# An LSTM step on one core: the low part of h from a scan over both tanhs

## The edit

The whole h leaves the path to the low part. The tanh of the cell is taken twice, into PSUM and again into SBUF. The low part comes from one scan over 16 numbers (1, times tanh c, times 1 + tanh o, minus the high part, times 8192), which needs the high part and the second tanh. The high and low part lie in one strip of 36 float16 numbers that also holds the scan's constants. The whole h is made on its own, for the output alone. The cell's scan takes its factors from PSUM, where the tanh of i is now written. TensorE has one product of i fewer between the high part and f's last four (nine instead of ten); that product is done later.

```diff
-        h_parts = sb("h_parts", [P, M, 2, B], F16)
+        low_by = sb("low_by", [P, N, 4])
+        h_all = sb("h_all", [P, 36], F16)
-        scan_in = sb("scan_in", [P, N, 3, 2])
+        scan_plus = sb("scan_plus", [P, N, 3])
...
+        scan_by = c_bank[:, N * 3:N * 6]
+        scan_i = scan_by[:, 1::3]
+        h_low_out = h_all[:, 0:N * 4]
+        h_minus = h_all[:, 19:19 + N * 4]
+        h_parts = h_all[:].rearrange("p (s x) -> p s x", s=2)[:, :, 3:18:4].rearrange("p s (m b) -> p s m b", m=M)
...
-                pe.wait_ge(h_hi_done, t + 1)
+                pe.wait_ge(h_hi_done, 2 * (t + 1))
                 low_weights(f_ps, F)
                 low_weights(g_ps, G)
-                high_part(i_ps, w_hi, I, halves=range(1))
+                high_part(i_ps, w_hi, I, last=1)
                 pe.wait_ge(h_lo_done, t + 1)
                 both_parts(f_ps, F).then_inc(f_done, 1)
                 both_parts(g_ps, G).then_inc(g_done, 1)
-                high_part(i_ps, w_hi, I, halves=range(1, M))
+                high_part(i_ps, w_hi, I, first=1)
...
                 act.activation(tanh_c, cell, ACT.Tanh, scale=0.5).then_inc(tanh_c_done, 1)
+                act.activation(low_by[:, :, 1], cell, ACT.Tanh, scale=0.5).then_inc(tanh_c_again, 1)
...
             def new_cell(t):
                 dve.wait_ge(cell_in_done, 2 * (t + 1))
-                dve.tensor_tensor_scan(scan_out, scan_by, scan_plus, 0.0, ALU.mult, ALU.add).then_inc(c_done, 1)
+                dve.tensor_tensor_scan(scan_out, scan_by, scan_plus[:].rearrange("p n e -> p (n e)"), 0.0, ALU.mult, ALU.add).then_inc(c_done, 1)
             def open_o(t):
                 dve.wait_ge(tanh_o_done, t + 1)
-                dve.tensor_scalar(o_gate[:], tanh_o[:], 1.0, H_LOW, ALU.add, ALU.mult).then_inc(o_gate_done, 1)
+                dve.tensor_scalar(low_by[:, :, 2], o_tanh, 1.0, None, ALU.add).then_inc(h_hi_done, 1)
...
             def h_whole(u, t):
-                dve.wait_ge(o_gate_done, t + 1)
-                dve.tensor_tensor(h_ring[:, (u + LAG) % U].rearrange("p m b -> p (m b)"), o_flat, tanh_c, ALU.mult)\
-                   .then_inc(h_done, 1)
-            def h_low(u, t):
-                dve.wait_ge(h_done, t + 1)
-                dve.scalar_tensor_tensor(out=h_parts[:, :, 0], in0=h_parts[:, :, 1], scalar=-H_LOW,
-                                         in1=h_ring[:, (u + LAG) % U], op0=ALU.mult, op1=ALU.add).then_inc(h_lo_done, 1)
+                dve.wait_ge(tanh_c_again, t + 1)
+                dve.scalar_tensor_tensor(out=h_ring[:, (u + LAG) % U].rearrange("p m b -> p (m b)"), in0=o_tanh, scalar=1.0,
+                                         in1=tanh_c, op0=ALU.add, op1=ALU.mult).then_inc(h_done, 1)
+            def h_low(t):
+                dve.wait_ge(h_hi_done, 2 * (t + 1))
+                dve.tensor_tensor_scan(h_low_out, low_flat, h_minus, 0.0, ALU.mult, ALU.subtract).then_inc(h_lo_done, 1)
```

More of the change, by code:

```diff
@@ L79, in lstm_residual @@
         tanh_o = sb("tanh_o", [P, M, B])
-        o_gate = sb("o_gate", [P, M, B])
         c_half = sb("c_half", [P, N])
-        scan_in = sb("scan_in", [P, N, 3, 2])
+        scan_plus = sb("scan_plus", [P, N, 3])
         out_sb = sb("out_sb", [P, LAG + T, M, B])
@@ L155, in lstm_residual @@
         tanh_c_done = sem("tanh_c_done")
-        o_gate_done = sem("o_gate_done")
+        tanh_c_again = sem("tanh_c_again")
         h_hi_done = sem("h_hi_done")
@@ L214, in low_weights @@
                     for m in range(M):
-                        pe.matmul(ps[:, m, 1], w_tile(w_lo, m, g, k), h_parts[:, k, 1],
+                        pe.matmul(ps[:, m, 1], w_tile(w_lo, m, g, k), h_parts[:, 1, k],
                                   start=False, stop=False, skip_group_check=True)
@@ L220, in both_parts, with high_part @@
                     for m in range(M):
-                        mm = pe.matmul(ps[:, m, 0:2], w_tile(w_hi, m, g, k), h_parts[:, k],
+                        mm = pe.matmul(ps[:, m, 0:2], w_tile(w_hi, m, g, k), h_parts[:, :, k],
                                        start=False, stop=(k == M - 1), skip_group_check=True)
                 return mm
[L225 to L229, removed]
+            def high_part(ps, w, g, first=0, last=M * M):
+                for n in range(first, last):
+                    k, m = divmod(n, M)
+                    pe.matmul(ps[:, m, 0], w_tile(w, m, g, k), h_parts[:, 1, k],
+                              start=False, stop=False, skip_group_check=True)
             def low_part(ps, g):
@@ L233, in low_part @@
                     for m in range(M):
-                        mm = pe.matmul(ps[:, m, 0], w_last[:, k, [O, I].index(g), m * P:(m + 1) * P], h_parts[:, k, 0],
+                        mm = pe.matmul(ps[:, m, 0], w_last[:, k, [O, I].index(g), m * P:(m + 1) * P], h_parts[:, 0, k],
                                        start=False, stop=(k == M - 1), skip_group_check=True)
@@ L296, in _ @@
             pe.wait_ge(ident_made, 2)
-            pe.wait_ge(cleared, 5)
+            pe.wait_ge(cleared, 6)
             for ps in (f_ps, g_ps):
-                pe.matmul(ps[:, :, 0], ident[:], h_parts[:, :, 0], start=False, stop=False, skip_group_check=True)
+                pe.matmul(ps[:, :, 0], ident[:], h_parts[:, 0], start=False, stop=False, skip_group_check=True)
             pe.wait_ge(xw_cut, 1)
@@ L331, in gate_tanhs @@
                 act.wait_ge(g_sum_done, t + 1)
-                act.activation(scan_g, g_sum.unsqueeze(2).to_broadcast(scan_g.shape), ACT.Tanh, scale=unscale_reg)\
+                act.activation(scan_plus[:, :, 0:2], g_sum.unsqueeze(2).to_broadcast([P, N, 2]), ACT.Tanh, scale=unscale_reg)\
                    .then_inc(tanh_g_done, 1)
@@ L351, in input_sums @@
                                ACT.Identity, bias=bias_sb[:, chunk:chunk + 1], scale=scale_a[:, 0:1]).then_inc(xw_read, 1)
-            act.wait_ge(cleared, 9)
+            act.wait_ge(cleared, 12)
             act.wait_ge(bias_scaled, 3)
@@ L372, in _ @@
             dve.memset(h_ring[:, 0:LAG], 0.0).then_inc(cleared, 1)
-            dve.memset(h_parts[:], 0.0).then_inc(cleared, 1)
+            dve.memset(h_all[:], 0.0).then_inc(cleared, 1)
             dve.memset(c_half[:], 0.0).then_inc(cleared, 1)
-            dve.memset(scan_in[:], 0.0).then_inc(cleared, 1)
-            dve.wait_ge(cleared, 5)
-            dve.memset(scan_in[:, :, 2, 0], 1.0).then_inc(cleared, 1)
+            dve.memset(scan_by, 0.0).then_inc(cleared, 1)
+            dve.memset(low_by[:], 0.0).then_inc(cleared, 1)
+            dve.wait_ge(cleared, 6)
+            dve.memset(scan_by[:, 2::3], 1.0).then_inc(cleared, 1)
+            dve.memset(h_minus[:, 0::4], -1.0).then_inc(cleared, 1)
+            dve.memset(low_by[:, :, 3], H_LOW).then_inc(cleared, 1)
             dve.memset(sum_by[:, :, 0], 0.0).then_inc(cleared, 1)
@@ L454, in _ @@
                 input_whole(first_ps[:, :, 1], 1, m)
-            dve.wait_ge(cleared, 9)
+            dve.wait_ge(cleared, 12)
             dve.wait_ge(x_in, 16)
             dve.wait_ge(x_rest_in, 16)
-            o_flat = o_gate[:].rearrange("p m b -> p (m b)")
             sum_flat = sum_by[:].rearrange("p n s -> p (n s)")
@@ L474, in carry @@
                 dve.wait_ge(tanh_f_done, t + 1)
-                dve.scalar_tensor_tensor(out=scan_carry, in0=tanh_f, scalar=1.0,
+                dve.scalar_tensor_tensor(out=scan_plus[:, :, 2], in0=tanh_f, scalar=1.0,
                                          in1=c_half[:], op0=ALU.add, op1=ALU.mult).then_inc(cell_in_done, 1)
@@ L481, in new_cell @@
                 dve.wait_ge(cell_in_done, 2 * (t + 1))
-                dve.tensor_tensor_scan(scan_out, scan_by, scan_plus, 0.0, ALU.mult, ALU.add).then_inc(c_done, 1)
+                dve.tensor_tensor_scan(scan_out, scan_by, scan_plus[:].rearrange("p n e -> p (n e)"), 0.0, ALU.mult, ALU.add).then_inc(c_done, 1)
+            o_tanh = tanh_o[:].rearrange("p m b -> p (m b)")
             def open_o(t):
                 dve.wait_ge(tanh_o_done, t + 1)
-                dve.tensor_scalar(o_gate[:], tanh_o[:], 1.0, H_LOW, ALU.add, ALU.mult).then_inc(o_gate_done, 1)
+                dve.tensor_scalar(low_by[:, :, 2], o_tanh, 1.0, None, ALU.add).then_inc(h_hi_done, 1)
             def h_high(t):
                 dve.wait_ge(tanh_c_done, t + 1)
-                dve.scalar_tensor_tensor(out=h_parts[:, :, 1], in0=tanh_o[:], scalar=1.0,
+                dve.scalar_tensor_tensor(out=h_parts[:, 1], in0=tanh_o[:], scalar=1.0,
                                          in1=tanh_c.rearrange("p (m b) -> p m b", b=B),
@@ L495, in h_whole, with add_x @@
             def h_whole(u, t):
-                dve.wait_ge(o_gate_done, t + 1)
-                dve.tensor_tensor(h_ring[:, (u + LAG) % U].rearrange("p m b -> p (m b)"), o_flat, tanh_c, ALU.mult)\
-                   .then_inc(h_done, 1)
-            def h_low(u, t):
-                dve.wait_ge(h_done, t + 1)
```

(20 more changed lines are left out.)

## The computation

```python
def step(carry, xw_t):                 # xw = x @ Wx + b
    prev_h, prev_c = carry
    a = xw_t + prev_h @ Wh
    i = sigmoid(a[:, :H]); f = sigmoid(a[:, H:2*H])
    o = sigmoid(a[:, 2*H:3*H]); g = tanh(a[:, 3*H:])
    next_c = f * prev_c + i * g
    next_h = o * tanh(next_c)
    return (next_h, next_c), next_h
out = x + hs
```

## The kernel as it stood

| what | value |
|---|---|
| time, median of 3 | 1889.91 us |
| profiled execution, its time and its span | 1887.01 us, 1885.2 us |
| granted TensorE clock | 1.00 |
| TensorE matmul busy | 1869.9 us, 99% |
| VectorE busy | 1377.7 us, 73% |
| ScalarE busy | 863.8 us, 46% |
| TensorE on the chain that ended last | 98% |
| tanh of i into SBUF (L335), mean of 1024 | 172 ns |
| tanh of the cell into PSUM (L343), mean of 1024 | 158 ns |
| first matmul of f's low-weight products (L215), longest; the rest, median | 189 ns; 166 ns |

### One profiled run, no edit

One profiled execution on the slowest core, in us unless ns is written; L12 is line 12 of the kernel. 1 busy time (PEld: TensorE's weight loads), 2 busy tenths in 40 slices (PEclk: granted clock), 3 DMA queues, 4 the chain that ended last, 5 costly groups with the idle time before them and its releaser, 6 DMA issues.

```text
span 1885.2 us, 122051 instructions
## 1 busy us (share of the span) xinstructions
PE 1869.9 (99%) x53210; PEld 1864.4 (99%) x53210; DVE 1377.7 (73%) x9822; ACT 863.8 (46%) x5621; POOL 5.8 (0%) x8
## 2 busy tenths in 40 slices
PE   8999999999999999999999999999999999999998
PEld 8999999999999999999999999999999999999997
DVE  5777777777777777777777777777777777777776
ACT  3444444444444444444444444444444444444443
POOL 1000000000000000000000000000000000000000
DMA  2000000000000000000000000000000000000000
GB/s 92 4 4 4 4 4 4 4 4 4 4 4 4 4 4 4 4 4 4 4 27 4 4 4 5 4 4 4 4 4 15 4 4 5 4 4 4 4 14 5
DMA packets 2233, 14.11 MB, mean 7 GB/s; under 512 B 416, under 2 KB 672, under 8 KB 1568
## 3 DMA queue, kind: packets, MB, share of 16 engines
q1 hardware_dynamic: 1696, 6.30, 0.8%
HBM read 4.20 MB, written 2.10 MB: 3 GB/s over the span
## 4 chain that ended last, share of the span: by engine, by line
PE 98%; DVE 1%; issue 0%; DMA 0%; ACT 0%; POOLq 0%; SPq 0%; POOL 0%; DVEq 0%
PE xw_ps L240 25%; PE o_ps L228 12%; PE i_ps L228 11%; PE f_ps L215 7%; PE f_ps L221 6%; PE o_ps L234 6%; PE g_ps L221 6%; PE i_ps L234 6%; PE g_ps L215 6%; PE o_ps L208 4%; PE i_ps L208 3%; PE f_ps L203 2%; PE g_ps L203 2%; PE f_ps L204 1%; PE g_ps L204 1%
## 5 line engine op out<-in xcount | busy, mean ns | idle before, releaser
L240 PE MATMUL xw_ps<-x_sb,wx_sb 128*128 128x32 f32 (+1 forms) x2016 | 616.6, 401 | 6.6 <-DVE wx_sb L364 6.6
L240 PEld LDWEIGHTS xw_ps<-x_sb,wx_sb 128*128 128x128 f32 x2016 | 505.9, 312 | 6.6 <-DVE wx_sb L364 6.6
L330 ACT ACTIVATE f_sum_ps<-f_sum_ps 128x4 f32<-128x4 f32 x1024 | 161.8, 158 | 745.0 <-DVE f_sum_ps L466 745.0
L228 PE MATMUL i_ps<-h_parts,w_hi 128*128 128x2 f16 x4092 | 392.2, 165 | 0.0
L208 PEld LDWEIGHTS i_ps<-xw_sb,ident 128*128 128x128 bf16 x3072 | 372.9, 174 | 0.0
L466 DVE TENSOR_TENSOR_SCAN f_sum_ps<-sum_by,f_ps 128x12 f32<-128x12 f32 x1024 | 190.7, 186 | 209.9 <-PE f_ps L221 182.2
L215 PE MATMUL f_ps<-h_parts,w_lo 128*128 128x2 f16 x4092 | 272.5, 171 | 2.5
L228 PEld LDWEIGHTS i_ps<-h_parts,w_hi 128*128 128x128 f16 x4092 | 267.3, 104 | 0.0
L475 DVE SCALAR_TENSOR_TENSOR scan_in<-f_sum_ps,c_half 128x4 f32<-128x4 f32 x1024 | 169.8, 166 | 120.3 <-ACT f_sum_ps L330 0.2
L221 PE MATMUL f_ps<-h_parts,w_hi 128*128 128x4 f16 x4092 | 257.6, 169 | 0.0
L221 PE MATMUL g_ps<-h_parts,w_hi 128*128 128x4 f16 x4092 | 253.4, 168 | 0.0
(11 more groups left out here) (78 smaller groups left out, 4713.4 us busy)
## 6 DMA issues: line engine op xcount, KB each, us to landing
x_sb<-x_p SPq DMA_DIRECT2D x1, 1984.0 KB, 10.7
wx_sb<-w_x SPq DMA_DIRECT2D x1, 1024.0 KB, 4.9
wh_sb<-w_h SPq DMA_DIRECT2D x1, 1024.0 KB, 7.3
out_p<-out_sb SPq DMA_DIRECT2D x1, 1020.0 KB, 4.8
out_p<-out_sb SPq DMA_DIRECT2D x1, 512.0 KB, 2.7
out_p<-out_sb SPq DMA_DIRECT2D x1, 448.0 KB, 2.5
out_p<-out_sb SPq DMA_DIRECT2D x1, 68.0 KB, 1.6
x_sb<-x_p SPq DMA_DIRECT2D x1, 64.0 KB, 4.6
```

Source lines behind the costliest of these rows:

```text
L228: pe.matmul(ps[:, m, 0], w_tile(w, m, g, k), h_parts[:, k, 1], start=False, stop=False, skip_group_check=True)
L240: return pe.matmul(xw_ps[:, chunk * n * B:(chunk + 1) * n * B], w_tile(wx_sb, m, g, k), x_sb[:, ts, k, :], start=(k == 0), stop=(k == KD - 1))
L330: act.activation(tanh_f, f_sum, ACT.Tanh, scale=unscale_reg).then_inc(tanh_f_done, 1)
```

## A guess before measuring

The prediction took the loop through h to bound the kernel: it loses about 27 ns a step, TensorE's own work caps the gain at some 24, times 1024 is 24 us. Forecast 1866 us, 8 in 10 between 1857 and 1885.

## On the chip

Run time went down by 1.4%.

The changed kernel takes 1863.42 us (median of 4 runs, 1862.42 to 1865.5) against 1890.26 us for the kernel before, timed beside it: a ratio of 0.986, 95% interval 0.9842 to 0.9877. That is 26.8 us, or 26 ns for each of 1024 steps. The profiled execution after has a span of 1863.7 us. The two profiled executions lie closer together, 1887.01 and 1865.5 us, so distances read from their lines differ by some 21 ns a step and not by 26.

A forecast was written before the change was run, and what follows sets the result against it.

The forecast's parts named there:

- the loop through h: Step-to-step chain through h, claimed to bound the kernel; its last steps start 1.82 us apart, and it loses about 27 ns.
- TensorE's 99%: Share of the span in which TensorE is busy before the change; the prediction said it does not bound the kernel.
- the product is worth 27 ns: Nine products instead of ten between the high part and f's last four: f, g and the cell come 27 ns earlier.
- the new low part is just in time: Low part's scan starts about 1003.21, takes an estimated 200 ns, ends near 1003.41, just in time for nine products.
- TensorE's own work: TensorE's work in an ordinary step, about 1.79 us; at most 25 to 30 ns a step can be gained.
- the sum: Loop loses about 27 ns, TensorE's own work caps the gain at some 24 ns, times 1024 is 24 us.
- the cap: Limit that TensorE's own work sets on the gain, taken as some 24 ns a step.
- The feared slow way: Second tanh waits for the first, whole h blocks VectorE, low part 25 ns late: 1896 us; chance of slower 0.11.

## Afterwards

### Why the prediction was right, and where its reasons were off

**The main cause.** The change is 26.8 us faster (1890.26 to 1863.42) because one product of i was moved from ahead of f's last four to behind them, which takes its 27 ns out of the loop through the cell and the high part of h, and because the low part was ready for that and no longer hangs on the o gate. Both are needed. The changed kernel with that product put back, ten ahead of f's last four as before, took 1892.4 us: without the order, the rest of the change loses 2.2 us. The kernel before with nine products and nothing else took 1917.87 us: without the new low part, the order loses 27.6 us.

**That the loop through h bounds the kernel, and not TensorE's 99%, was right, by a small margin.** The last steps, in which TensorE is idle, went from 1.82 to 1.80 us, as the others did, and two products more for TensorE in every step of the changed kernel cost 46 ns of their 53.

**That the product is worth 27 ns was right.** From ten to nine in the changed kernel the time fell by 29.0 us, 28 ns a step.

**That the new low part is just in time was right.** The prediction let the scan start 0.20 us after the high part's start and put it at 200 ns; it starts at 0.20 and takes 191 ns. With nine products f's last four begin 0.46 us after the high part's start, against 0.48 before. They begin 0.07 us after the end of the scan, where a product that waits for VectorE starts 0.05 us after it, so some 0.02 us are left.

**That the low part gains by not waiting for the whole h was right, but why was not seen.** The prediction read that the low part ended 0.27 us after the high part and did not ask what set that distance. It was also the end of a second loop: f's last four, o's last products, the tanh of o, the o gate, the whole h, the low part. In the kernel before, that loop was nearly as long as the first, and moving the product makes it longer, since o's products come 27 ns later. So the order alone was a loss of 27.6 us, a whole product a step, and not merely no gain. With nine products in the kernel before and the gate still made, but the whole h made from both tanhs without it, the time was 1884.2 us, 33.7 us below that with nine alone. The changed kernel makes the whole h off this loop. From the tanh of o its low part needs only 1 + tanh o (L491), which is there at 1002.55, 0.13 us before the scan starts.

**That TensorE's own work caps the gain at 24 ns a step was wrong in size.** The work itself was put at 1.79 us a step, and that was right: with two products more in every step TensorE sets the pace of the changed kernel, at 1.840 us, and less their 0.053 us that is 1.787. The prediction worked out 25 to 30 ns from it, but took 24 into its sum without a reason. The step gained 26 ns, and the two products cost 46 ns instead of 53 (1908.86 against 1863.42 us), so some 7 ns are still to spare and the limit lay near 26 + 7 = 33 ns. It did not bind.

**That the rest of the change costs nothing was wrong.** Held against one product's 28 ns it took 2.2 us off the gain. One cost was not in the sum at all: the high part, written as every fourth float16 number of a strip, takes 169 ns instead of 158. The strip alone, put into the kernel before, cost 6.7 us (1896.99 us), though there the low part's operation grew too, from 161 to 169 ns. Some of it comes back in the changed kernel. With ten products its trace has 168.1 us in all for the carry (the old cell times the f gate) and 194.7 us for the cell's scan, both in the loop, against 169.8 and 197.1 in the kernel before: together 4.1 us less. Both had their operands moved by the change; that this made them shorter was not tried by itself.

The Trainium skill, "Advanced Engine Details and Errata", section "SBUF Cachelines", says that accesses which go to another 16-byte line each time pay a penalty, and that two hits on a line are needed. The trace agrees in direction: four numbers within 12 bytes took 158 ns, the same four spread over 26 bytes 169. That this penalty is the cause is not shown.

That 1866 us came within 3 us of the result is partly luck: the cap, which did not bind, took 3 ns a step from the 27, and the rest of the change, which the sum left out, took about 2.

**That the tanh of i in PSUM gains little was right.** It took 171 ns there and 172 in SBUF. The prediction's reason was that the carry, which the cell also waits for, ends at the same time, so that a shorter tanh would not help; the tanh did not even get shorter. The Trainium skill, "ScalarE: Activation LUTs", section "Step-by-step: what each stage is for", calls PSUM the lower-latency destination of ScalarE. The two tanhs of the cell in the changed kernel agree: 158 ns into four neighbouring numbers of PSUM, 173 ns into SBUF. The tanh of i does not; it writes every third number of PSUM, and whether that is the reason was not tried.

**The feared slow way did not come.** It was that the second tanh of the cell waits for the end of the first and holds up the whole h and, behind it, the low part, for 1896 us. The second tanh started 0.07 us after the first, not at its end at 0.16, and the low part's scan started 0.03 us after the high part's end. Its price did not follow from its own numbers either: a low part 25 ns later than nine products need would still have left 2 of the 27 ns.

### What to carry to other kernels

Before moving work from ahead of a wait to behind it, follow every loop that passes through the work behind it: here the order cost 27.6 us alone and brought 29.0 us once the second loop had been cut. In this kernel an operation that starts 0.03 to 0.04 us after the end of another that it depends on, in every step, may be held by it, even where the profile shows no idle time before it. The whole h stood so behind the o gate in the kernel before, and just as close behind the high part; only moving the product showed that it had no room on the gate's side. When a part of a change brings nothing by itself, ask what it makes possible before it is left out.

### What the runs showed of the hardware that was not expected

An operation of VectorE that had to wait for two semaphores of ScalarE itself started 0.10 us after the later one's producer had ended; with an operation ahead of it that took the earlier wait, it was 0.03 us (in the kernel with nine products and the whole h made from both tanhs). Taking that operation out cost 77.2 us (1961.4 against 1884.2) although it did no needed work. Whether the second wait or the empty time of 0.29 us ahead of the operation makes the difference was not tried; the carry, which has one wait, started 0.03 us after its producer in the kernel before with 0.12 us of empty time ahead of it.
